# Gated cross-attention block: the opening's order changed, four weight sums in the second chunk

### What is the reference?

```python
# x: (2, 2048, 512) f32; ctx: (2, 128, 512); 16 heads of 32; Wq, Wk, Wv, Wo: 512 x 512
def attention(query, key, value):
    Q, K, V = (split_heads(a @ W + b) for a, W, b in ((query, Wq, bq), (key, Wk, bk), (value, Wv, bv)))
    attn = softmax(einsum('bhqd,bhkd->bhqk', Q, K) * 32 ** -0.5)
    return merge_heads(einsum('bhqk,bhkd->bhqd', attn, V)) @ Wo + bo

def ffn(x):                       # k0: (1024, 2048), k1: (2048, 2048), k2: (2048, 512), boolean
    dense = lambda k, h: h @ where(k, 1.0, -1.0)
    h = relu(s0 * dense(k0, concatenate([x, -x], -1))) * 2
    h = relu(s1 * dense(k1, h)) * 2
    return s2 * dense(k2, h)

x = x + tanh(g_xattn[0]) * attention(layernorm(x), ctx, ctx)
x = x + tanh(g_ffn[0]) * ffn(layernorm(x))
```

### What does the change do?

In the opening, the second half of each key step moves: KP and KM stand at the head of a step (`EARLY`) and two steps ahead of the scores that read them. V is computed in two halves of 256 columns, in two steps. The subtraction that makes the queries' low part becomes an item of its own (QD). The scalars' arithmetic stands ahead of the queries, without the scaling of `bo`, which becomes an item (BO). PV follows from the third step on, and PV of unit 0 stands behind PT of unit 1. From its third unit on, the exponentials wait for the transposes instead of the split behind them.

Two loads move: k1's quarter 3 ahead of the second chunk's tokens, k2 and quarter 1; quarter 2 from slot 18 to the slot behind the first layer (slot 9). Of the weight sums, (2, 4), (3, 2), (3, 3) and (3, 4), of which the last stood in slot 9 of chunk 1 already, stand in slots 11, 15, 19 and 23 of chunk 1, and those left in chunk 0 stand further apart; before, (2, 4), (3, 2) and (3, 3) stood in slots 36, 39 and 41 of chunk 0.

```diff
-    FIRST = first(..., ("CQ", 0), ("CQ", 1), ("CX", 0),
-                  ("CQ", 2), ("CQ", 3), ("CX", 1), ("Q", 0), ("Q", 1), ("QP", 0), ("K", 0), ("KP", 0), ("K", 1),
-                  ("QP", 1), ("KM", 0), ("KP", 1), ("KM", 1), ("S", 0))
-    BETWEEN = {0: first(("V", 0)), 1: first(("VP", 0), ("Q", 2), ("K", 2)),
-               2: first(("QP", 2), ("KP", 2), ("KM", 2), ("SCALARS", 0)), 3: first(("Q", 3), ("K", 3), ("XB", 0)),
-               4: first(("QP", 3), ("KP", 3), ("KM", 3), ("XB", 1), ("CO", 0)),
-               5: first(("K", 4), ("CL", 0), ("CO", 1)), 6: first(("KP", 4), ("K", 5), ("CL", 1), ("CO", 2)),
-               7: first(("KP", 5), ("K", 6), ("CL", 2), ("CO", 3)), 8: first(("KP", 6), ("K", 7), ("CL", 3)),
-               9: first(("KP", 7), ("W0", 0))}
+    FIRST = first(..., ("CQ", 0), ("CQ", 1), ("CQ", 2),
+                  ("CQ", 3), ("CX", 0), ("CX", 1), ("SCALARS", 0), ("Q", 0), ("Q", 1), ("QP", 0), ("QD", 0),
+                  ("K", 0), ("KP", 0), ("QP", 1), ("KM", 0), ("K", 1), ("KP", 1), ("KM", 1), ("QD", 1), ("S", 0))
+    EARLY = {1: first(("KP", 2), ("KM", 2)), 2: first(("QP", 2), ("VP", 0)), 3: first(("KP", 3), ("KM", 3)),
+             4: first(("QP", 3)), 5: first(("KP", 4)), 6: first(("KP", 5)), 7: first(("KP", 6)), 8: first(("KP", 7))}
+    MIDDLE = {0: first(("V", 0), ("K", 2)), 1: first(("V", 1), ("Q", 2)), 2: first(("QD", 2), ("K", 3)),
+              3: first(("Q", 3), ("BO", 0)), 4: first(("QD", 3), ("XB", 0), ("K", 4), ("CO", 0)),
+              5: first(("XB", 1), ("K", 5), ("CL", 0), ("CO", 1)), 6: first(("K", 6), ("CL", 1), ("CO", 2)),
+              7: first(("K", 7), ("CL", 2), ("CO", 3)), 8: first(("CL", 3)), 9: first(("W0", 0))}
     for k in range(U + 2):
-        FIRST += first(*((kind, k + ahead) for kind, ahead in (("S", 1), ("EX", 0), ("PV", -2)) if 0 <= k + ahead < U))
-        FIRST += BETWEEN.get(k, [])
+        FIRST += EARLY.get(k, [])
+        FIRST += first(*((kind, k + ahead) for kind, ahead in (("S", 1), ("EX", 0)) if 0 <= k + ahead < U))
+        FIRST += first(("PV", k - 2)) if k > 2 else []
+        FIRST += MIDDLE.get(k, [])
         FIRST += first(("PT", k - 1)) if 0 <= k - 1 < U else []
+        FIRST += first(("PV", 0)) if k == 2 else []
...
-    FIRST += first(("WO", 0), ("WO", 1), ("N2", 0), ("N2", 1), ("V", 1), ("T2", 0), ("T2", 1))
+    FIRST += first(("WO", 0), ("WO", 1), ("N2", 0), ("N2", 1), ("V", 2), ("V", 3), ("T2", 0), ("T2", 1))
...
     LATE_WEIGHTS = ({6: (0, 0), 11: (1, 0), 13: (0, 1), 16: (0, 2), 18: (2, 0), 20: (0, 3), 22: (1, 1), 24: (0, 4),
-                     26: (1, 2), 28: (3, 0), 29: (1, 3), 31: (1, 4), 32: (2, 1), 34: (2, 2), 35: (2, 3), 36: (2, 4),
-                     37: (3, 1), 39: (3, 2), 41: (3, 3)}, {9: (3, 4)})
+                     26: (1, 2), 28: (3, 0), 30: (1, 3), 32: (1, 4), 34: (2, 1), 36: (2, 2), 38: (2, 3), 40: (3, 1)},
+                    {11: (2, 4), 15: (3, 2), 19: (3, 3), 23: (3, 4)})
...
             load_k1(sp, 0)
+            sp.wait_ge(wq_lo, KT)
+            load_k1(sp, 3)
             sp.wait_ge(n1_ready, NT)
             sp.wait_ge(xb_ready, NT)
             load(Y_flat, x_v[1], x_loaded)
             load(W2[:, :, :].bitcast(u32), by_rows(k2), k2_in)
             load_k1(sp, 1)
-            sp.wait_ge(wq_lo, KT)
-            load_k1(sp, 3)
...
-                    if f == 0 and slot == ("L1", 1, P2):
-                        sp.wait_ge(v_done, BATCHES)
+                    if f == 0 and slot == ("L2P", GROUPS - 1, 1):
+                        sp.wait_ge(v_done, 2 * BATCHES)
                         load_k1(sp, 2)
...
-                if a or n >= 2:
+                if a == 0 and n >= 2:
+                    act.wait_ge(p_turned, n - 1)
+                if a:
                     act.wait_ge(p_lo, nth(a, NU, n - 2))
...
+                    b, half = divmod(n, 2)
+                    columns = slice(half * D // 2, (half + 1) * D // 2)
                     for k in range(KT):
-                        last = mm(bank[:, :], ctxT[:, k, n * P:(n + 1) * P], Wv_f[:, k, :],
-                                  start=k == 0, stop=k == KT - 1)
+                        last = mm(bank[:, columns], ctxT[:, k, b * P:(b + 1) * P], Wv_f[:, k, columns],
+                                  start=k == 0, stop=k == KT - 1, skip_group_check=True)
```

More of the change, by code:

```diff
@@ L116, in first @@
         return [(0, (kind, n)) for kind, n in items]
-    FIRST = first(("LN", 0), ("LN", 1), ("N1", 0), ("N1", 1), ("T1", 0), ("T1", 1), ("CQ", 0), ("CQ", 1), ("CX", 0),
-                  ("CQ", 2), ("CQ", 3), ("CX", 1), ("Q", 0), ("Q", 1), ("QP", 0), ("K", 0), ("KP", 0), ("K", 1),
-                  ("QP", 1), ("KM", 0), ("KP", 1), ("KM", 1), ("S", 0))
-    BETWEEN = {0: first(("V", 0)), 1: first(("VP", 0), ("Q", 2), ("K", 2)),
-               2: first(("QP", 2), ("KP", 2), ("KM", 2), ("SCALARS", 0)), 3: first(("Q", 3), ("K", 3), ("XB", 0)),
-               4: first(("QP", 3), ("KP", 3), ("KM", 3), ("XB", 1), ("CO", 0)),
-               5: first(("K", 4), ("CL", 0), ("CO", 1)), 6: first(("KP", 4), ("K", 5), ("CL", 1), ("CO", 2)),
-               7: first(("KP", 5), ("K", 6), ("CL", 2), ("CO", 3)), 8: first(("KP", 6), ("K", 7), ("CL", 3)),
-               9: first(("KP", 7), ("W0", 0))}
+    FIRST = first(("LN", 0), ("LN", 1), ("N1", 0), ("N1", 1), ("T1", 0), ("T1", 1), ("CQ", 0), ("CQ", 1), ("CQ", 2),
+                  ("CQ", 3), ("CX", 0), ("CX", 1), ("SCALARS", 0), ("Q", 0), ("Q", 1), ("QP", 0), ("QD", 0),
+                  ("K", 0), ("KP", 0), ("QP", 1), ("KM", 0), ("K", 1), ("KP", 1), ("KM", 1), ("QD", 1), ("S", 0))
@@ L235, in gated_block_kernel @@
             sem(n) for n in ("ident_made", "ident_zero", "v_ones", "half_made", "masks_made"))
-        const_tanh, const_step = sem("const_tanh"), sem("const_step")
+        const_tanh, const_step, bo_ready = sem("const_tanh"), sem("const_step"), sem("bo_ready")
         ctx_turned, ctx_taken = sem("ctx_turned"), sem("ctx_taken")
@@ L455, in attend @@
                     if n == 0:
-                        pool.wait_ge(const_step, 5)
+                        pool.wait_ge(bo_ready, 1)
                         pool.wait_ge(x_loaded, 16)
@@ L710, in follow_scalars @@
                     .then_inc(const_step, 1)
-                dve.wait_ge(bo_in, 16)
-                V_.tensor_scalar(bo_b[:, :], bo_b[:, :], tanh_x, None, ALU.mult).then_inc(const_step, 1)
             def words(w):
@@ L721, in follow_sign @@
                 for n, shift in enumerate((8, 16)):
-                    dve.wait_ge(const_step, 6 + n)
+                    dve.wait_ge(const_step, 5 + n)
                     V_.scalar_tensor_tensor(out=sign_bits, in0=sign_bits, scalar=shift, in1=sign_bits,
@@ L725, in follow_sign @@
                         .then_inc(const_step, 1)
-                dve.wait_ge(const_step, 8)
+                dve.wait_ge(const_step, 7)
                 dve.wait_ge(masks_made, 2)
@@ L729, in follow_sign @@
                     .then_inc(const_step, 1)
-                dve.wait_ge(const_step, 9)
+                dve.wait_ge(const_step, 8)
             def attend_first(item):
@@ L790, in attend @@
                             in1=xs[:, k % 2, 0, :], op0=ALU.mult, op1=ALU.subtract).then_inc(xs_lo, 1)
-                if kind == ("QP" if first else "Q"):
+                if kind == ("QD" if first else "Q"):
                     dve.wait_ge(q_split, nth(a, NG, n))
@@ L919, in prepare @@
                         dve.wait_ge(bv_in, 16)
-                    dve.wait_ge(v_done, n + 1)
-                    V_.tensor_tensor(Vf, banks[FIRST_BANK["V", n]][:, :], bv_b, ALU.add).then_inc(v_float, 1)
+                    dve.wait_ge(v_done, 2 * n + 2)
+                    V_.tensor_tensor(Vf, banks[FIRST_BANK["V", 2 * n]][:, :], bv_b, ALU.add).then_inc(v_float, 1)
                     dve.wait_ge(v_hi, n + 1)
@@ L940, in prepare @@
                         .then_inc(wq_lo, 1)
+                if kind == "BO":
+                    dve.wait_ge(bo_in, 16)
+                    V_.tensor_scalar(bo_b[:, :], bo_b[:, :], tanh_x, None, ALU.mult).then_inc(bo_ready, 1)
                 if kind == "CL":
@@ L1029, in released @@
                     return first_lo, CUT[kind] + n + 1
-                return {"CX": (ctx_taken, n + 1), "K": (k_float, n + 1), "V": (v_float, n + 1), "PT": (p_lo, n + 1),
+                return {"CX": (ctx_taken, n + 1), "K": (k_float, n + 1), "V": (v_float, n // 2 + 1), "PT": (p_lo, n + 1),
                         "Q": (q_split, nth(a, NG, n)), "S": (p_ready, nth(a, NU, n)),
@@ L1045, in begin @@
                 before = user_before(FIRST_ITEMS, FIRST_BANK, item)
-                if before is not None:
+                if before is not None and not (kind == "V" and n % 2):
                     pe.wait_ge(*released(before, 0))
```

### What did one profiled run look like?

One profiled execution on the slowest core, in us unless ns is written; L12 is line 12 of the kernel. 1 busy time (PEld: TensorE's weight loads), 2 busy tenths in 40 slices (PEclk: granted clock), 3 DMA queues, 4 the chain that ended last, 5 costly groups with the idle time before them and its releaser, 6 DMA issues.

```text
span 1597.0 us, 46107 instructions
## 1 busy us (share of the span) xinstructions
PE 1533.0 (96%) x19856; PEld 1302.6 (82%) x19856; DVE 939.8 (59%) x1938; ACT 674.1 (42%) x1568; POOL 168.0 (11%) x273
## 2 busy tenths in 40 slices
PE   5697989999999999999999999999999999999998
PEld 3476678888988888898888988888898888889887
DVE  4675875655656565565656556565655656565441
ACT  3343154452535445253544435254443525444231
POOL 2200202011020200102020110202011020201100
PEclk9799999999999999999999999999999999999999
DMA  7443225242332425343242423324252432424100
GB/s 224 96 103 73 47 71 90 48 94 61 94 67 63 99 46 99 58 94 68 79 83 51 97 55 97 65 81 81 51 98 55 97 65 75 87 50 98 28 29 14
DMA packets 278226, 120.95 MB, mean 76 GB/s; under 512 B 243464, under 2 KB 259848, under 8 KB 277896
## 3 DMA queue, kind: packets, MB, share of 16 engines
q1 hardware_dynamic: 275960, 117.48, 34.2%
q10 hardware_dynamic: 2064, 0.53, 0.1%
HBM read 37.76 MB, written 16.78 MB: 34 GB/s over the span
## 4 chain that ended last, share of the span: by engine, by line
PE 79%; DVE 9%; ACT 5%; issue 3%; DMA 3%; POOL 1%; SPq 0%; DVEq 0%; ACTq 0%; POOLq 0%
PE bank L1243 19%; PE bank L1244 19%; PE bank L1210 6%; PE bank L1211 6%; PE bank L1260 6%; PE bank L1261 6%; ACT Pf L520 2%; PE bank L1111 2%; PE bank L1112 2%; PE bank L1113 2%; PE bank L1127 2%; PE bank L1129 2%; PE bank L1128 2%; DVE nmax L797 2%; DMA PT<-Phl 1%
## 5 line engine op out<-in xcount | busy, mean ns | idle before, releaser
L1243 PE MATMUL bank<-H,W 128*128 128x128 f16 x6720 | 778.3, 219 | 5.2 <-ACT C L613 4.0
L1244 PE MATMUL bank<-H,W 128*128 128x128 f16 x6720 | 778.0, 219 | 0.0
L1243 PEld LDWEIGHTS bank<-H,W 128*128 128x128 fp8e5 x6720 | 655.4, 98 | 17.4 <-ACT C L613 9.8
L1244 PEld LDWEIGHTS bank<-H,W 128*128 128x128 fp8e5 x6720 | 657.4, 98 | 7.1
L1210 PE MATMUL bank<-hT,W 128*128 128x256 f16 x1024 | 228.5, 274 | 7.3 <-DVE h L852 5.4
L1211 PE MATMUL bank<-hT,W 128*128 128x256 f16 x1024 | 228.5, 274 | 0.0
L520 ACT ACTIVATE Pf<-bank,nmax 128x128 f32<-128x128 f32 x512 | 146.4, 369 | 155.2 <-DVE nmax L797 144.8
L1260 PE MATMUL bank<-W,h 128*128 128x512 fp8e5 x512 | 195.2, 381 | 1.6 <-DVE h L845 1.6
L1261 PE MATMUL bank<-W,h 128*128 128x512 fp8e5 x512 | 195.0, 381 | 0.0
L469 POOL TENSOR_TENSOR attn<-pvs 128x128 f32<-128x128 f32 x120 | 76.0, 633 | 1016.5 <-DVE pvs L810 1016.5
L837 DVE TENSOR_TENSOR C<-bank,C 128x256 f32<-128x256 f32 x180 | 76.3, 424 | 161.7 <-ACT C L613 89.8
(11 more groups left out here) (129 smaller groups left out, 1919.4 us busy)
## 6 DMA issues: line engine op xcount, KB each, us to landing
Qst<-q_bounce SPq DMA_DIRECT2D x120, 128.0 KB, 2.8
Y<-in_x_dram SPq DMA_DIRECT2D x16, 512.0 KB, 3.8
R<-X SPq DMA_DIRECT2D x16, 512.0 KB, 3.5
q_bounce<-Qhl SPq DMA_DIRECT2D x120, 64.0 KB
out_dram<-R SPq DMA_DIRECT2D x15, 512.0 KB, 2.7
W<-in_L_ffn_k_dram SPq DMA_DIRECT2D x8, 512.0 KB, 7.9
W<-in_L_ffn_k_dram SPq DMA_DIRECT2D x2, 1024.0 KB, 19.1
PT<-Phl SPq DMA_TRANSPOSE x120, 3.1
```

The costliest lines, as they stand in the source:

```text
L1243: mm(o, w, H0[:, 0, i, b_of, :], start=first, stop=False, skip_group_check=True)
L1244: last = mm(o, w, H0[:, 1, i, b_of, :], start=False, stop=i == PAIRS - 1, skip_group_check=True)
```

### How long did it take before?

| | before |
| --- | --- |
| median of three runs | 1595.79 us |
| profiled execution: its time, its span | 1598.79 us, 1597.0 us |
| granted TensorE clock, mean | 0.987 |
| busy: TensorE, VectorE, ScalarE, GpSimd | 1533.0, 939.8, 674.1, 168.0 us (96, 59, 42, 11%) |
| one weight sum (128 partitions), VectorE | 2.20 to 2.28 us |

### Faster or slower?

Faster: a run takes 1.6% less time than it did.

| | before | changed |
| --- | --- | --- |
| median | 1597.0 us (1595.55 to 1598.28, 4 runs) | 1571.65 us (1570.58 to 1572.46, 4 runs) |
| ratio, 95% interval | | 0.9841, 0.9824 to 0.9858 |
| profiled execution: its time, its span | 1598.79, 1597.0 us | 1570.58, 1568.8 us |
| granted TensorE clock, mean | 0.987 | 0.996 |

A forecast was written before the change was run, and what follows sets the result against it. TensorE, busy for 96% of the span, was taken to set the time; 1595.8 - 7 (opening) - 13 (first chunk) + 1 (second chunk) = 1577 us, between 1567 and 1587, faster by over 0.2% at 0.94.

The forecast's parts named there:

- -7 (opening): Opening attention: of TensorE's 16.4 us of waits (9.9 for GpSimd's masked keys, 6.5 for weights' low parts), 7 us counted.
- -13 (first chunk): First chunk's feed-forward part: 11 of 12.9 us of TensorE waits go, plus 2 us for matmuls at a low granted clock.
- +1 (second chunk): Second chunk: three moved sums cost VectorE 7 us beside an always busy TensorE; 1 us counted for stalls.
- the early key parts push each maximum back: Opening, in the case for 1600 us: early key parts delay the maxima, helping leave only 5 us of the gain.
- The late load: First chunk: VectorE stands still for k1's third quarter, issued at 132.98, landing 6.27 us later; TensorE loses 7.5 us at L1120.
- The backlog of the sums: First chunk, L1210: 5.4 us wait ends on VectorE's sums of 2.20 to 2.28 us; three, about 7 us, leave.
- The way to the other side: Strongest contrary case: early load holds up query and weight transposes, 5 us gain left, four sums stall TensorE 9 us: 1600 us.

### Why was the prediction right in its direction and range, and where its sum missed?

The forecast was 1577 us, 19 us less than before, from the sum -7 (opening), -13 (first chunk), +1 (second chunk). Measured were 1571.65 us against 1597.0, that is 25.35 us less, and by stretches -14.25, -12.78 and +1.59 us. The main cause of the gain is that TensorE no longer waits in two places: 9.9 us in the opening for masked keys, and 7.5 us in chunk 0 behind VectorE, which stood still for a late load. With only the opening's order put back the kernel took 1585.07 us (13.4 more), with only the late load put back 1580.85 us (9.2 more), with only the weight sums put back 1574.28 us (2.6 more). These add up to 25.2 us, so the three parts hardly depend on each other, and about nothing is left over for the earlier load of k1's quarter 3, which wasn't put back.

**The opening: mechanism right, size about half of what was measured.** The forecast took TensorE's 9.9 us of waits on GpSimd and 6.5 us on VectorE's splits, and said "I count 7 us of the 16.4". This is the step that failed. From the first key product to the feed-forward part the opening became 13.39 us shorter. All of the 9.9 us went. The splits' 6.5 us became 5.8, and other small waits came up. Net, 8.50 us of idle time left the stretch, 1.5 more than counted. The larger miss is the clock, for which the opening's term had nothing: the granted clock rose from 0.82 to 0.94, and the same work kept TensorE busy for 41.50 instead of 46.39 us, 4.89 us less. (The other 0.86 of the 14.25 us came ahead of the first key product: its first matmul began at 20.05 us before, at 19.24 in the changed kernel, but at 20.10 and 20.15 in the two kernels with the same opening that had only the late load or only the weight sums put back. So this part isn't shown to be a gain of the change.) The forecast counted clock in chunk 0, where it gave 1.93 us (2 forecast), and not in the opening, where the table before showed 0.71 and 0.74.

**What in the opening gave it.** With the keys of units 4 to 7 made one step later alone, the kernel took 1579.37 us, 7.7 more, and 7.2 us of waits on GpSimd came back. With the keys' second half put back behind the weighted values of its step it took 1574.27 us, about 2.5 more. With the scalars' arithmetic put back in the middle it took 1574.35 us, about 2.5 more as well. The last two are small beside the spread of the ratios (about 0.0016 to either side), so they rest on the traces. From the first matmul of the first key product (0.2 us ahead of the cut used above) to the feed-forward part, each in its own profiled execution:

| kernel | length, us | TensorE idle | TensorE busy | granted clock |
| --- | --- | --- | --- | --- |
| changed | 54.77 | 13.11 | 41.66 | 0.94 |
| keys of units 4 to 7 one step later | 61.76 | 19.94 | 41.82 | 0.92 |
| keys' second half behind the weighted values | 56.61 | 15.79 | 40.82 | 0.94 |
| scalars' arithmetic in the middle | 57.01 | 15.60 | 41.41 | 0.94 |
| the opening's whole order as before | 67.74 | 21.18 | 46.56 | 0.82 |

(The two other kernels with the changed opening had the same 13.11 us of idle time, and 42.13 and 41.81 us of busy time.) Each of the three adds idle time, and none adds the busy time of a lower clock. Singly they add 6.83, 2.68 and 2.49 us of idle time, 12.0 in all, where the whole order adds only 8.07; the 4.9 us of busy time came back only with the whole order. So it is in part chance that the three times add up to nearly the 13.4 us. The parts overlap, and what the halves of V and the exponentials' earlier release are worth, which weren't tried alone, stays open, as does which waits pulled the clock down. The forecast named the scalars, but had the keys' place inside a step only as a cost ("the early key parts push each maximum back"): it was a gain of about 2 us.

**The late load: right.** The forecast said that VectorE stands still for the load of k1's quarter 2, "and TensorE loses 7.5 us at L1120". Put back alone, the load made VectorE stand for 8.2 us and TensorE for 7.4 us, and cost 9.2 us in all. In its trace chunk 0 took 8.15 us more, 2.07 of them busy time (granted clock 0.95 instead of 0.98). With the change the load is issued at 96.25 us instead of 132.34, and nothing waits for it.

**The backlog of the sums: right in kind.** The forecast took 5.4 us at the end of chunk 0 for VectorE's backlog of sums. With the sums put back, and the load early, 5.4 us returned, so it wasn't left over from the stall. With the change 1.6 us of it stay. Chunk 0 took 12.78 us less, where 13 were forecast.

**The second chunk: nearly.** 1 us was forecast and 1.59 measured. That hides more: idle time rose by 3.22 us, since VectorE's sums of 2.2 to 2.3 us stand ahead of work that TensorE waits for, and 1.63 us came back because the half-speed stretch that had followed the 5.4 us wait was gone. With the sums put back the wait was there again, and chunk 1 took 95.06 us, 94.76 of them busy, against 96.29 and 92.64.

**The way to the other side** was a time of 1600 us, with the queues held up by the early load and each sum stalling TensorE in full. It didn't come: the wait for the transposes by DMA was 3.2 us before and is 3.3 us, and the sums brought 3.3 us of waits in chunk 1, not 9.

### What carries over to other kernels?

When waits of several microseconds leave a latency-bound stage, count the clock too: here over a third of the opening's gain was the same matmuls running faster. But it isn't in fixed proportion to the idle time: with the keys of units 4 to 7 late, 6.83 us of idle time came back and the busy time stayed. Look for what one engine's program order ties together: a key part that nobody needed yet, placed behind an operation that waits for TensorE, slowed a step from 3.35 to 3.89 us. Work moved out of a backlog costs again where it lands: moving the three sums saved 3.7 us in chunk 0 (107.43 us with them, 103.74 without) and cost 1.2 us in chunk 1 (95.06 without them, 96.29 with), so ask for a place where the engine idles and nobody waits.

### What did the runs show of the hardware?

**VectorE's smallest operations took as long as GpSimd's large ones beside them.** In the kernel before, VectorE's scalar arithmetic of step 2 ran beside GpSimd's masking of keys and addition of the bias:

```profile
38.81 1.14 DVE L712 TENSOR_SCALAR bo_b<-bo_b,c 128x512 f32<-128x512 f32 x1
...
40.05 2.04 DVE L723 SCALAR_TENSOR_TENSOR w_mask<-w_mask 128x1 uint32<-128x1 uint32 x2
```

```profile
38.64 2.22 POOL L432 TENSOR_TENSOR h<-Fp,own_head 128x512 f16<-128x512 f16 x2
40.82 1.26 POOL L439 TENSOR_TENSOR X<-Y,bo_b 128x512 f32<-128x512 f32 x1
```

In the changed kernel, where they stand ahead of the queries and GpSimd is idle:

```profile
16.87 0.35 DVE L727 SCALAR_TENSOR_TENSOR w_mask<-w_mask 128x1 uint32<-128x1 uint32 x2
```

The same two operations on one element per partition took 2.04 us and 0.35 us, and the slow pair ended at 42.09 us, when GpSimd's addition did (42.08). Two more runs agree: with the opening's whole order put back the pair ran beside GpSimd's masking and took 1.69 us, ending at 40.46 when the masking did (40.45); with only the scalars' arithmetic put back in the middle it fell where GpSimd was idle and took 0.35 us again. The Trainium skill ("SBUF — State Buffer", the section "SBUF: two separate sides") says that VectorE and GpSimd share a pair of ports that is locked for a whole instruction, against VectorE operations in a two-port mode or with two SBUF inputs, and that the loser blocks; the trace agrees, with 0.35 against 2.04 us. What the block cost there wasn't tried. The chain that ended last runs through the slow pair, but TensorE waited for GpSimd's keys until 41.00 us anyway, and stood only 0.21 us more for the split that VectorE made behind the pair.

**The same matmul at two speeds.** The granted clock was 0.82 over the opening before, with TensorE idle for 21.61 of 68.00 us, and 0.94 after, with 13.11 of 54.61 us. In the opening before, matmuls of 256 columns stood like this (start, length):

```profile
43.91 0.42 PE L1113 MATMUL bank<-xT,Wq_lo 128*128 128x256 f16 x1
44.12 0.42 PE L1111 MATMUL bank<-xT,Wq_hi 128*128 128x256 f16 x1
...
45.02 0.27 PE L1111 MATMUL bank<-xT,Wq_hi 128*128 128x256 f16 x1
45.13 0.27 PE L1112 MATMUL bank<-xT,Wq_hi 128*128 128x256 f16 x1
```

In a low stretch they begin 0.21 us apart, in the others 0.11 us apart, half of it. With the opening's old order and chunk 0's gain kept, the clock was 0.82 in the opening and 1.00 in chunk 0. The amount of idle time doesn't settle it alone: that chunk 0 had 8.43 us of idle time, the changed kernel's has 6.53 us and a clock of 0.98, and the opening with the keys of units 4 to 7 late had 19.94 us of idle time and a clock of 0.92. The Trainium skill ("TensorE: Matmul & The Clock Gate", the section "What's actually happening") tells of two levels, 1.2 and 2.4 GHz, of which the lower is the state of rest and activity brings the higher; the trace agrees with the two levels, with the 0.21 and 0.11 us.
